# Rotated tokens, nine reciprocal steps moved into the second chunk's output, and outputs accumulated by token

## The edit

The tokens of each core are rotated on the host so that its own quarter begins at block 1; the query selection disappears, and key blocks are ordered 1 to 5, 0, 6, 7. The halo rows come from the wrapped tokens, and masks and rotation tables are made per core. Block 0 goes through the last unit's second half once more. Nine of the 32 steps (three quads, the first three key blocks) run among the second chunk's last value steps, outputs and the tail. Two of them (7 and 8) take all four reciprocals on ScalarE. `stay_warm` goes from the tail and the loop's head. Outputs of the second attention are accumulated by token together with the residual, so the copy, turn and addition behind the loop disappear. In the first chunk the first four projections use two pairs of banks with their query part evicted by VectorE, the first two projections of the second chunk are moved into the first, and a value step of the first chunk holds two windows of all heads in place of four windows of half of them. In the prologue the first tokens are normalised and turned earlier. In the second chunk the last normalisation of unit 0 moves from VectorE to ScalarE, and a residual addition to GpSimd.

```diff
-UNIT_BANKS = [(3, 4), (0, 1), (2, 3)]
+UNIT_SLOTS = [(0, 4), (3, 2), (0, 3)]
+KEY_BLOCKS = [1, 2, 3, 4, 5, 0, 6, 7]
+KEY_POS = [(0, 3), (3, 2), (5, 3)]
+OWN_BLOCK = 1
+EARLY_QUADS = (1, 2, 0)
+ALL_ACT = (7, 8)
+FOURTH = {0: 3, 1: 2, 2: 3, 3: 2, 4: 3}
...
+        SCHEDULE = [(quad, pos) for quad in EARLY_QUADS for pos in range(EARLY_POS)]
+        EARLY = len(SCHEDULE)
+        SCHEDULE += [(quad, pos) for quad in range(QUADS) for pos in range(EARLY_POS if quad in EARLY_QUADS else 0, BLK)]
...
             def proj(c, p):
-                need(t, k_ev, n)
+                need(t, k_ev, n - 1 if n < AHEAD[0] else n)
...
             def weigh_values(c, v):
...
+                k, part = divmod(v, 2) if c == 0 else STEPS[v]
+                windows = range(part * WINS, (part + 1) * WINS) if c == 0 else range(P // SUB)
+                pairs = slice(0, NP_) if c == 0 else slice(part * 4, part * 4 + 4)
...
+                    if c == 0 and p == NP_ - 3:
+                        proj(1, 0)
                     if c == 0 and p == NP_ - 1:
-                        t.wait_ge(wvo_ev, 4)
-                        relative(CB)
-                        relative(CB + 1)
+                        proj(1, 1)
...
+            values_out(1, 0, left)
...
+            den(0)
+            values_out(1, 0, right)
+            den(1)
+            weigh_values(1, 6)
+            den(2)
+            values_out(1, 1, left)
+            den(3)
+            values_out(1, 1, right)
+            weigh_values(1, 7)
...
+            values_out(1, 2, left)
+            den(4)
+            turn_in(1)
+            values_out(1, 2, right)
+            den(5)
+            values_out(1, 3, left)
+            gate(1)
+            values_out(1, 3, right)
+            key(1)
             t.wait_ge(x1_done, 4)
-            stay_warm(idle_late, WARM_TAIL[0], 4)
+            z(0)
+            value(1)
+            den(6)
             turn_in(2)
+            z(1)
+            gate_mixed(2)
             turn_mid(1)
-            gate_key_mixed(2)
+            z(2)
+            key_mixed(2)
             project(1)
-            stay_warm(idle_late, WARM_TAIL[1], 4)
             value(2)
-            stay_warm(idle_late, WARM_TAIL[2], 4)
+            den(7)
+            z(3)
             turn_keys(1)
+            den(8)
+            z(4)
+            z(5)
             turn_mid(2)
-            stay_warm(idle_late, WARM_TAIL[3], 4)
-            project_queries()
+            den(9)
             project(2)
-            stay_warm(idle_late, WARM_TAIL[4], 4)
...
+            for n in range(EARLY + 1, STEPS_B):
+                if n + 2 < STEPS_B:
+                    den(n + 2)
+                z(n)
...
             def output(pair):
...
-                t.matmul(ps[:, OUT_BANK, 0:NQ], wout[:, p, :], g_sb[:, p % 2, :], start=(p == 0), stop=(p == NP_ - 1)).then_inc(o_ps, 1)
+                for k in range(QSEL):
+                    lo = LAST_ROWS if k == 0 else 0
+                    mm = t.matmul(x4[lo:, k, :], g_pad[:, pair % 2, k * P + lo:(k + 1) * P], wout[:, pair, :], start=False,
+                                  stop=(pair == NP_ - 1 and k == QSEL - 1))
...
-            stay_warm(idle_late, WARM_END[0], 5)
-            t.wait_ge(o_ev, 1)
-            for k in range(QSEL):
-                mm = t.transpose(ps[:, 0, k * P:(k + 1) * P], o_t[:, k * P:(k + 1) * P], ident[:])
-            mm.then_inc(o_turned, 1)
...
-            a.copy(o_t[:, P - 1:], ps[:, OUT_BANK, 0:NQ]).then_inc(o_ev, 1)
...
-            for quarter in range(QUARTERS - 1):
-                select_queries(quarter)
...
-            d.tensor_tensor(x4, blocks(ps[:, 0, 0:QSEL * P]), xq[:], ALU.add).then_inc(x4_done, 1)
```

More of the change, by code:

```diff
@@ L137, in layouts @@
         first = quarter * OWN
-        at = np.maximum(np.arange(first - 1, first + OWN), 0)
+        turn = first - OWN_BLOCK * P
+        order = (np.arange(NT) + turn) % NT
+        at = order[FIRST_Q:FIRST_Q + NQ]
+        keys = order.reshape(BLK, P)[KEY_BLOCKS].reshape(NT)
         own = {
+            "rot_cos": rows(cos[keys]), "rot_sin": rows(sin[keys]),
             "cos_q": np.tile(cos[at].T, (HB, 1)), "sin_q": np.tile(sin[at].T, (HB, 1)),
-            "mine": np.broadcast_to((np.arange(QUARTERS) == quarter).astype(np.float32), (P, QUARTERS)),
+            "keep": np.broadcast_to((order[::P] != 0).astype(np.float32), (P, BLK)),
             "has_prev": np.full((P, 1), float(quarter > 0), np.float32),
         }
-        x = a["L0_attn_a_x"][b].reshape(BLK, P, E).transpose(1, 0, 2)
-        maps.append({**shared, "x": x, "rest": pack(REST, {**whole, **own})})
+        x = a["L0_attn_a_x"][b][order].reshape(BLK, P, E).transpose(1, 0, 2)
+        maps.append({**shared, "x": x, "mask": band_mask(turn), "rest": pack(REST, {**whole, **own})})
     return [{f"in_{k}": np.ascontiguousarray(v) for k, v in m.items()} for m in maps]
@@ L277, in program @@
         idle_zeroed = sem("idle_zeroed")
-        st0, mv0, lnv0, rstd0, xn0, xt_ps, xt_ev = sems("st0 mv0 lnv0 rstd0 xn0 xt_ps xt_ev")
+        st0, mv0, lnv0, rstd0, xt_ps, xt_ev, xt_halo = sems("st0 mv0 lnv0 rstd0 xt_ps xt_ev xt_halo")
+        xn0 = [sem(f"xn0_{half}") for half in range(2)]
         guard_stored, xn_stored = sems("guard_stored xn_stored")
@@ L316, in unit_rows, with unit_blocks, unit_all @@
             first, n = UNITS[u]
-            return first, n, slice(first % CB, first % CB + n), slice(first * P, (first + n) * P)
+            slot, whole = UNIT_SLOTS[u]
+            return first, n, slice(slot + whole - n, slot + whole), slice(first * P, (first + n) * P)
+        def unit_blocks(u):
+            first, n = UNITS[u]
+            return [0, 6, 7] if u == 2 else list(range(first, first + n))
+        def unit_all(u):
+            slot, n = UNIT_SLOTS[u]
+            return n, slice(slot, slot + n)
@@ new lines, in program, with phase_of, recips @@
+        for quad in range(QUADS):
+            first = PHASES[-1][1]
+            PHASES.append((first, first + (LATE_POS if quad in EARLY_QUADS[:2] else BLK)))
+        PHASE_ENDS = [end - 1 for _, end in PHASES]
+        QUERY_TURN = EARLY_QUADS + (QUADS - 1,)
+        def phase_of(n):
+            return next(i for i, (first, end) in enumerate(PHASES) if first <= n < end)
+        def recips(n):
+            return r_early[:, n % EARLY_SLOTS] if n < EARLY else r_late[:, (n - EARLY) % LATE_SLOTS]
@@ L411, in _ @@
             g = nc.gpsimd
-            for view in (relkey, xT[:, 0:HALO], xT[:, HALO + NT:], zeros[:], fx[:, 0:1], x3[:, 0:1]):
+            for view in (relkey, fx[:, 0, 0:1]):
                 g.memset(view, 0.0).then_inc(cleared, 1)
@@ new lines, in project @@
+                if u == 1:
+                    t.wait_ge(f_ls, len(UNITS))
+                if u == 2:
+                    t.wait_ge(key_kept, u)
+                for k in range(n):
+                    mm = t.matmul(k_bank(u, k, 1), x3_block(u, pos + k), R["wqkv"][:, E:2 * E], start=True, stop=True)
+                mm.then_inc(b_kps, 1)
+                for k in range(n):
+                    mm = t.matmul(v_bank(u, k, 1), x3_block(u, pos + k), R["wqkv"][:, 2 * E:], start=True, stop=True)
+                mm.then_inc(b_vps, 1)
@@ new lines, in den @@
+            def den(n):
+                quad, pos = SCHEDULE[n]
+                if keys_for(n) > max((keys_for(k) for k in range(n)), default=0):
+                    t.wait_ge(key_kept, keys_for(n))
+                if quad not in [other for other, _ in SCHEDULE[:n]]:
+                    t.wait_ge(mq_done, QUERY_TURN.index(quad) + 1)
+                bank = fourth_bank(n)
+                users = [k for k in range(n) if fourth_bank(k) == bank]
+                if users and users[-1] not in ALL_ACT:
+                    t.wait_ge(r_dve, divided(users[-1]) + 1)
+                need(t, ln_done, n)
+                for r in range(ROWG):
+                    rows = slice(r * P // ROWG, (r + 1) * P // ROWG)
+                    mm = t.matmul(ps[:, ACT_BANK + r if r < ACT_ROWS else bank, 0:NQ], kT[rows, pos * P:(pos + 1) * P], mq[rows, quad, :],
+                                  start=True, stop=True)
+                    if r == ACT_ROWS - 1:
+                        mm.then_inc(den_a, 1)
+                mm.then_inc(den_d, 1)
@@ new lines, in z @@
+            def z(n):
+                phase = phase_of(n)
+                first, end = PHASES[phase]
+                if n in (0, EARLY) or weights_for(n) > weights_for(n - 1):
+                    t.wait_ge(wf_first if n < EARLY else wf_next, weights_for(n))
+                if n not in ALL_ACT:
+                    t.wait_ge(r_dve, divided(n) + 1)
+                t.wait_ge(r_act, n + 1)
+                for pair in range(2):
+                    if n == first:
+                        need(t, z_ev, 2 * phase - 1 + pair)
+                    for h in range(2):
+                        r = 2 * pair + h
```

(198 more changed lines are left out.)

870 lines of the change are left out of this document (451 added, 419 removed).

## What the kernel has to compute

```python
x = x + attn_a(layernorm(x))   # 16 heads of 64, softmax in a band of +-16 tokens, relative positions
x = x + ffn(layernorm(x))
x = x + attn_b(layernorm(x))
x = x + ffn(layernorm(x))

def ffn(x):
    x_prev = shift_by_one_token(x)             # zeros before the first token
    xr, xk = mu_r * x + (1 - mu_r) * x_prev, mu_k * x + (1 - mu_k) * x_prev
    return sigmoid(xr @ W_r) * (square(relu(xk @ W_k)) @ W_v)

def attn_b(x):                                 # 16 heads of 8, every token with every token
    q, k, v = split(x @ w_qkv + b_qkv)
    q, k = elu(q) + 1, elu(k) + 1
    num = rope(q) @ rope(k).T
    den = q @ k.T                              # divided element by element, no softmax
    return (num / den) @ v @ w_out + b_out
```

## The kernel as it stood

| what | us |
|---|---|
| median of two timed runs | 249.3 (241.26 and 257.33) |
| the profiled execution's own time | 241.38 |
| its span on the slowest core (the eight: 237.8 to 239.6) | 239.6 |
| busy: TensorE, VectorE, ScalarE, GpSimd | 217.5, 161.8, 137.4, 100.0 |

### One profiled run, no edit

One profiled execution on the slowest core, in us unless ns is written; L12 is line 12 of the kernel. 1 busy time (PEld: TensorE's weight loads), 2 busy tenths in 40 slices (PEclk: granted clock), 3 DMA queues, 4 the chain that ended last, 5 costly groups with the idle time before them and its releaser, 6 DMA issues.

```text
span 239.6 us, 4968 instructions; the slowest of 8 cores (237.8 to 239.6 us)
## 1 busy us (share of the span) xinstructions
PE 217.5 (91%) x1997; PEld 146.8 (61%) x1997; DVE 161.8 (68%) x270; ACT 137.4 (57%) x233; POOL 100.0 (42%) x123
## 2 busy tenths in 40 slices
PE   5998899789998999997688999889999998999994
PEld 2684467566797976675477998544444444444452
DVE  5645279896331159989955153788999998899543
ACT  3125778745720028997345023534999889798412
POOL 1000538768458005363526030045798999020000
PEclk9999999999999999999979999999999999999999
DMA  5817899925699000000000000000034000000000
GB/s 150 270 66 192 175 251 306 203 52 178 144 214 177 0 3 0 3 3 0 1 3 0 3 0 1 3 0 0 7 81 115 0 0 3 0 3 0 4 0 22
DMA packets 12694, 15.77 MB, mean 66 GB/s; under 512 B 864, under 2 KB 9600, under 8 KB 12288
## 3 DMA queue, kind: packets, MB, share of 16 engines
q1 hardware_dynamic: 12672, 15.46, 26.7%
HBM read 12.49 MB, written 2.97 MB: 65 GB/s over the span
## 4 chain that ended last, share of the span: by engine, by line
PE 56%; DVE 17%; ACT 16%; issue 6%; POOL 2%; DMA 1%; SPq 0%; DVEq 0%; ACTq 0%
PE ps L694 12%; PE ps L908 7%; ACT arena L1168 5%; ACT arena L1163 5%; PE ps L684 5%; PE ps L889 5%; PE ps L637 5%; PE ps L653 4%; PE ps L634 3%; DVE sm L1288 3%; PE ps L662 2%; PE ps L918 2%; ACT kt L1014 2%; PE ps L603 2%; DVE fbuf L1341 2%
## 5 line engine op out<-in xcount | busy, mean ns | idle before, releaser
L1507 DVE RECIPROCAL arena<-ps 128x257 f32<-128x257 f32 x32 | 54.5, 1753 | 4.5 <-PE ps L889 4.5
L908 PE MATMUL ps<-arena,pt 128*64 128x257 f32 x256 | 34.6, 392 | 0.9 <-ACT arena L1168 0.8
L436 POOL TENSOR_TENSOR sm<-sm,mx 128x512 f32<-128x512 f32 x16 | 16.7, 1044 | 34.9 <-DVE mx L1292 34.9
L694 PE MATMUL ps<-wvo,arena 128*128 128x128 f32 x256 | 30.7, 277 | 0.0
L694 PEld LDWEIGHTS ps<-wvo,arena 128*128 128x128 f32 x256 | 29.4, 192 | 0.8
L1163 ACT ACTIVATE arena<-ps 128x771 f32<-128x771 f32 x32 | 26.0, 813 | 6.0 <-PE ps L889 6.0
L431 POOL TENSOR_TENSOR rm<-rm,mask 128x512 f32<-128x512 f32 x12 | 14.6, 1234 | 31.5 <-DMA rm<-relative 31.5
L1168 ACT ACTIVATE arena<-arena 128x771 f32<-128x771 f32 x32 | 27.1, 846 | 0.8
L1305 DVE COPY arena<-ps 128x512 f32<-128x512 f32 x16 | 10.8, 683 | 23.2 <-PE ps L684 23.2
L908 PEld LDWEIGHTS ps<-arena,pt 128*64 128x64 f32 x256 | 15.8, 136 | 16.1 <-issue 9.0
L889 PE MATMUL ps<-xw,kbuf 32*128 32x257 f32 x256 | 22.9, 427 | 1.2 <-ACT arena L1163 1.2
(11 more groups left out here) (176 smaller groups left out, 346.0 us busy)
## 6 DMA issues: line engine op xcount, KB each, us to landing
rm<-relative SPq DMA_DIRECT2D x12, 256.0 KB, 5.7
xw<-normalised SPq DMA_DIRECT2D x4, 512.0 KB, 10.3
relative<-fbuf SPq DMA_DIRECT2D x6, 264.0 KB, 3.0
rest_in<-in_rest SPq DMA_DIRECT2D x1, 1543.5 KB, 16.2
band<-in_band SPq DMA_DIRECT2D x1, 1028.0 KB, 8.0
xw<-rotated SPq DMA_DIRECT2D x8, 128.5 KB, 3.0
rm<-relative SPq DMA_DIRECT2D x8, 128.0 KB, 4.9
arena<-in_value SPq DMA_DIRECT2D x1, 1024.0 KB, 10.3
```

The costliest lines, as they stand in the source:

```text
L694: mm = t.matmul(ps[:, Y_BANKS[k // 2], (k % 2) * P:(k % 2 + 1) * P], zh[:, h, k * P:(k + 1) * P], wvo[:, h, :], start=(h == 0), stop=(h == ...
L908: mm = t.matmul(ps[h * D:(h + 1) * D, Z_BANKS[pair], 0:NQ], wf[:, quad % 2, r, jb].rearrange("p a d -> p (a d)"), r_buf[:, jb, r, :], star ...
L1507: d.reciprocal(r_buf[:, s % BLK, ACT_ROWS, :], ps[:, DVE_BANKS[s % 2], 0:NQ]).then_inc(r_dve, 1)
```

## On the chip

Faster: a run takes 6.5% less time than it did.

The changed kernel takes 226.74 us (median of 11 runs, 225.3 to 229.63), the kernel before 242.84 us (median of 10) on the same chips. The ratio is 0.935, with a 95% interval of 0.931 to 0.939: 6.5% or 15.8 us faster.

The account below looks back on a forecast made before the run. Three engines were taken as nearly level in the loop of 32 steps: VectorE 1.75 us, TensorE 1.67, ScalarE 1.66. The terms summed to about 20 us off 241.4, some taken back by new waits: 223 us, range 216 to 233.

Parts of the forecast that it names:

- The term of 9 us for the early steps: Loop and stretch before it: nine steps fewer shorten the loop by about 17 us, the stretch grows about 8, 9 net.
- the 1 us given for the block done again: Second chunk's outputs and tail: block 0 done once more adds about 1 us.
- That the zeros could simply be displaced: Second chunk's outputs and tail: the nine steps' TensorE work displaces 6.6 us of matmuls on zeros and one or two of idleness.
- The projections of the second chunk: Ahead of the second chunk's outputs: its first two projections, where TensorE is the chain, and their eviction waits, about 4 us.
- larger value steps and earlier outputs: Value steps and first outputs: larger steps and an earlier start bring about 2 us.
- The lighter VectorE in the second chunk: Second chunk: less work on VectorE brings 1.5 us.
- Prologue and first projections: Start of the kernel: the prologue gives perhaps 0.5 us, the doubled banks of the first four projections 1.5 us.
- Outputs by token: Behind the loop: the copy, the turn and the addition of 0.57 us disappear, 1.5 us gained.
- The rival of the prediction: Last unit's chain to the last keys lengthens more than the loop sheds, second chunk no shorter: about 247 us, chance 0.02.

## Looking back

### Why the prediction was right, and which of its terms were not

The prediction gave 223 us, in a range of 216 to 233, by a sum of parts that came to 20 us, less a little for new waits; measured were 226.7 us, a ratio of 0.935 to the kernel before. Direction and main cause were right, and the size came out near in part by luck: on core 0, where the clock was 1.000 in both kernels and the gain was 16.7 us, three terms of the sum were too large by 6.7 us together, and two too small by 3.2.

**The main cause** is that nine of the 32 steps of the second attention run while TensorE would otherwise wait, or work on zeros. With these nine put back behind the tail and all else unchanged, the kernel took 240.9 us instead of 226.7, a ratio to the kernel before of 0.992 (0.986 to 0.998). On core 0 the stretch from the keys of the first unit to the last product of the loop then took 109.7 us against 97.3, and in a second such kernel, with the steps quad by quad in a plain loop, 112.4 us. A step needs 0.65 us for its denominators and 1.02 us for its products on TensorE, nine of them 15 us. The loop was 17.3 to 17.7 us shorter without them, and the stretch ahead of it only 2.2 to 5.3 us longer with them. Between 140 and 160 us TensorE was busy for 19.35 us of 20 in the changed kernel, and for 14.35 us with the steps put back, zeros included.

**The term of 9 us for the early steps was mis-sized; it came to 4.8.** The prediction took 17 us off the loop and let 8 us come back as a longer stretch before it. On core 0 the loop became 14.1 us shorter (57.1 to 43.05) and the stretch from the keys of the first unit to the loop 9.3 us longer (45.0 to 54.3). So it was mostly the 17 us that failed. A step of the old loop takes 57.1 / 32 = 1.78 us and not 1.87, a figure that stood in no row, so nine are 16.1; and the new outputs by token, which the prediction priced only behind the loop, take 2.1 us more in it.

The other half, 8 us against 9.3, came near because two errors cancelled. The room was larger than the 6.6 us of zeros and one or two of idleness: in the kernel before, TensorE was busy for 41.3 of these 45.0 us, 92%, but 7.9 of them were zeros, so 11.6 us were free. With the steps put back, 6.6 us of zeros and 6.6 or more of waits were free. And the rest of the change took more than the 1 us given for the block done again: with the steps put back this stretch was 4.0 us longer than in the kernel before, and 7.1 in the second such kernel. The tail alone became 4.2 to 4.4 us longer: there the last unit has three blocks instead of two and its small operations wait for VectorE and ScalarE in turn, up to 1.75 us at a time. How much of it is the third block alone stays open.

**That the zeros could simply be displaced was right in its effect.** In the kernel before they weren't idle ballast: without them it became 2.5% slower (1.4 to 3.6%). TensorE, idle for up to 2.7 us between small operations, had its clock granted at the lower level, 0.66 in the mean of 20 us. In the changed kernel the early steps stand in these places, and its granted clock from 140 to 160 us is 1.00 without zeros in its tail.

**The projections of the second chunk** moved up: forecast 4 us, and another 2 for larger value steps and earlier outputs. Put back alone the projections cost 3.4 us by the medians and 4.0 by the ratios. The first of them costs nothing in its new place: on core 0 the first chunk takes 22.4 us from first to last scores before and after, as the chain of its last rounds goes through VectorE and GpSimd. The second still stands behind the last scores. From their end to the first weighted values it takes 7.5 us on every core, with the projections put back 11.0. The stages around them gained 3.0 + 1.3 us together against the kernel before, not 6. So the larger value steps and earlier outputs, a guess of 2 us that no row stood for, can have brought under 1 us; they weren't tried alone.

**The lighter VectorE in the second chunk** was forecast at 1.5 us. With the two operations back on it this stage took 34.4 us instead of 31.9, so 2.5 us; against the kernel before it gained 2.3. VectorE was busy for 31.75 of 34 us in it, so most of the work taken off this engine came back as time.

**Prologue and first projections** were forecast at 0.5 and 1.5 us and brought 4.6 on a core that no transfer held up, where the first scores start at 23.6 us instead of 28.2. The chain of both kernels parts the two: the first projection starts at 15.75 us instead of 18.70, so the prologue brought 2.9 us, and the four projections up to the first scores take 7.8 us instead of 9.5, so the doubled banks brought 1.7. On the slowest core of the profiled execution the first scores start at 24.1 us, but then the chain goes through a store of 6.3 us and the load of the value weights of 9.7 us, and TensorE waits 1.1 us for it. Its last scores of the first chunk start at 48.55 us, and at 51.06 us on the slowest core of the kernel before. So on the core that sets the time the gain up to there was 2.5 us and not 4.6; a slow store and a load behind it are a limit that doesn't show in the chain of the kernel before.

**Outputs by token** were forecast at 1.5 us, from the copy, the turn and the addition behind the loop. Behind the loop the gain was 0.7 us. Inside it three matmuls of 128 columns for a pair take the place of one of 257: 0.98 us in the chain instead of 0.63, six times in the loop, where TensorE is the chain for the most part, and 2.01 instead of 1.14 us for the last two. The residual became a matmul of 0.84 us as well. With outputs by feature put back the kernel took 224.9 us, a ratio to the kernel before of 0.929 (0.918 to 0.939). The times can't tell it from the changed kernel's 0.935; the traces of core 0 have it 1.9 us ahead. The prediction had looked only at the end and not at what the new form costs in the loop.

**The rival of the prediction** was that the interleaved steps would lengthen the chain to the last keys by more than the loop sheds, and that the second chunk would be no shorter. The first half has its condition fulfilled in part: the stretch up to the loop did get longer, by 9.3 us against the kernel before and by 2.2 to 5.3 us against the kernels with the steps put back. But the loop shed 14.1 us against the one and 17.3 to 17.7 against the others. The second half didn't come: the second chunk up to its keys took 31.9 us instead of 34.2. The Trainium skill, "TensorE: Matmul & The Clock Gate", section "Architectural detail: the array is 16× 32×32, not 1× 128×128", says that ScalarE and VectorE take their instructions strictly in order. The trace agrees as far as it goes: on core 0 of the changed kernel a reciprocal of 1.77 us starts at 158.17 us, and an addition of the last unit, whose matmuls end at 159.61, starts at 159.85, about where the reciprocal ends. What such operations lose there was less than what TensorE won.

### What to carry to other kernels

Look for a stretch in which a chain of small operations holds the engine that later bounds a loop, and ask which steps of that loop already have their inputs: here nine steps of 1.67 us on TensorE cost 2 to 5 us there instead of 17 in the loop, and they kept the clock up as the filler had done. A busy share that contains filler hides room: take the filler and every wait out of the sum first, and then price what else the change puts into the same stretch. And when an output is rearranged to spare work behind a loop, price the new form inside the loop: if the engine is the limit there, 0.35 us more in each of six places was more than what it saved at the end, 0.4 to 0.7 us.

### What the hardware showed unexpectedly

In the kernel before without the matmuls on zeros in its tail and at the head of its loop, the granted clock of TensorE fell to the lower level around idle stretches of 2.69 and 2.16 us between short matmuls. The timeline of its slowest core has

```profile
153.41 0.66 PE L703 MATMUL ps<-ident,fbuf 128*128 128x128 f32 x2 [2.69 <-DVE fbuf L1341]
...
154.53 2.08 PE L723 MATMUL ps<-mixed_w,fx 128*128 128x128 f32 x8
...
162.49 0.44 PE L761 MATMUL ps<-ident,kbuf 128*128 128x128 f32 x2 [2.16 <-DVE kbuf L1412]
```

and the eight records of `L723`, which take 1.10 us at 2.4 GHz in the kernel before, take 2.08 us at 1.2 GHz. In all of 150 to 170 us the mean granted clock was 0.66. The Trainium skill, "TensorE: Matmul & The Clock Gate", section "What's actually happening", says that the array's clock is set by how busy it has been of late and that it rests at 1.2 GHz; the trace agrees.
